# Degree sums on ScalarE, an on-chip centred projection and a VectorE MLP norm in a four-layer graph kernel

### What does this kernel compute?

```python
h = relu(layernorm(x)); x = x + L0(h, adj)   # graph attention, then a GIN step with an MLP
h = relu(layernorm(x)); x = x + L1(h, adj)   # edge weights softmaxed over a row, two weights, a bias
h = relu(layernorm(x)); x = x + L2(h, adj)   # Chebyshev basis of order 3 of the normalised Laplacian
h = relu(layernorm(x)); x = x + L3(h, adj)   # pair attention plus a self term

# L0, the parts that the change touches
h = x @ Wp + bp
weighted_adj = softmax(where(adj <= 0, -inf, leaky_relu(h @ a_src + (h @ a_dst).T))) * adj
h_gat = relu(layernorm(weighted_adj @ h) * gat_g + gat_b)
z = ((1 + eps) * h_gat + adj @ h_gat) @ W1 + b1
z = relu(layernorm(z) * mlp_g + mlp_b)
L0 = relu(z @ W2 + b2 + h_gat)

# L1: out + bias;  L2: d = sum(adj, axis=-1) ** -0.5, L = eye - d * adj * d
```

### What was edited?

- The degree sums come from ScalarE, which copies the row tiles of `adj` with an accumulator, and no longer from 32 TensorE matmuls. `deg_row` is spread from two f16 parts; `recip_row` and `root_row` use another PSUM bank.
- The projection weight and its bias are centred on the chip: TensorE multiplies them with `I - 1/128`. The features after attention then have a mean of zero, so `heads_gain` is one multiplication over 512 columns in place of four that subtract the mean.
- The normalised MLP values are written by VectorE (`apply`, four `tensor_scalar`) and no longer by ScalarE (four activations).
- GpSimd adds the bias of L1 to a copy of `x`; the bias matmul of L1 is gone.
- `late_feats` reads the features from the PSUM bank with a combined factor (`pair_shares`).
- All the engines' lists are in a new order. On ScalarE `adj_high1` stands behind `exp.1`, on TensorE `pair_weights` stands behind `x_turn.0`.

The core of the diff (of the lists only the first lines for GpSimd and ScalarE are shown; declarations and the packing of the inputs are left out):

```diff
 ORDER = {
     "pool": """
-        adj_low0 adj_low1 layer_weights gat_low.0 gat_low.1 l2_self.0 l2_self.1""".split(),
+        adj_low0 layer_weights adj_low1 gat_low.0 gat_low.1 l1_bias.0 l1_bias.1 l2_self.0 l2_self.1""".split(),
     "act": """
-        s_root.0 s_root.1 x_apply.0 x_apply.1 x_turn.0 counts x_turn.1 project.0 scores.0 adj_high0
-        adj_high1 exp.0 scores.1 project.1 exp.1 degrees deg_row heads_root.0 edge_exp gat_out.0
-        recip_row heads_root.1 gin.0 root_row gat_out.1 f_root.0 gin.1 edge_high mlp_apply.0 att_0
-        mlp_turn.0 f_root.1 att_1 mlp_apply.1 att_2 m_root.0 mlp_turn.1 att_3 l1_apply.0 l1_high.0
...
+        s_root.0 s_root.1 x_apply.0 x_apply.1 x_turn.0 counts x_turn.1 scores.0 adj_high0 project.0
+        exp.0 project.1 scores.1 exp.1 adj_high1 heads_root.0 degrees gat_out.0 edge_exp heads_root.1
+        degree_root gin.0 recip_row deg_row gat_out.1 f_root.0 root_row gin.1 edge_high mlp_turn.0 att_0
+        f_root.1 att_1 m_root.0 att_2 mlp_turn.1 att_3 l1_apply.0 l1_high.0 att_own m_root.1 off.0
...
                                fill=0.0, base=0, channel_multiplier=1)
             pool.memset(eps_col[:], LN_EPS).then_inc(S["consts"], 1)
             pool.memset(four[:], -4.0)
+            pool.memset(most[:], 1.0 - 1.0 / P).then_inc(S["pool_chain"], 1)
             pool.memset(unsplit[:], 1.0 / SPLIT)
             pool.affine_select(out=ident16[:], in_=ones16[:], pattern=[[-1, P]], compare_op=ALU.is_equal,
                                fill=0.0, base=0, channel_multiplier=1)
             pool.affine_select(out=tri[:], in_=ones16[:], pattern=[[1, P]], compare_op=ALU.is_gt,
                                fill=0.0, base=0, channel_multiplier=-1)
+            chained += 1
+            pool.wait_ge(S["pool_chain"], chained)
+            pool.affine_select(out=centre[:], in_=most[:], pattern=[[-1, P]], compare_op=ALU.is_equal,
+                               fill=-1.0 / P, base=0, channel_multiplier=1)
             pool.affine_select(out=not_last[:], in_=ones[:, 0:1], pattern=[[0, 1]], compare_op=ALU.is_gt,
                                fill=0.0, base=E - 1, channel_multiplier=-1)
             pool.iota(kcol1[:], pattern=[[0, 1]], base=1, channel_multiplier=1,
...
                     pool.wait_ge(S["g_hg"], q + 1)
                     pool.wait_ge(S["g_hi"], q + 1)
                     pool.tensor_tensor(g_hl[:, q, 1], g_hg[:, q], g_hl[:, q, 0], ALU.subtract).then_inc(S["g_lo"], 1)
+                elif name == "l1_bias":
+
+                    pool.wait_ge(S["x1_done"], q + 1)
+                    pool.wait_ge(S["rows_loaded"], 16)
+                    pool.tensor_tensor(x_b[:, q], x_all[:, q],
+                                       rows[:, R_L1].unsqueeze(1).broadcast_to([P, T, P]), ALU.add).then_inc(
+                        S["x1_biased"], 1)
                 elif name == "l2_self":
 
                     pool.wait_ge(S["n_hT"], q + 1)
                                        accum_out=small[:, K_CNT, t:t + 1]).then_inc(S["counted"], 1)
                 elif name == "degrees":
 
+                    for t in range(T):
+                        act.wait_ge(S[f"adj_n{t}_loaded"], 16)
+                        ins = act.activation(scratch[:, t], adj_n[:, t], ACT.Copy, accum_out=small[:, K_DEG, t:t + 1])
+                    ins.then_inc(S["deg_made"], 1)
+                elif name == "degree_root":
                     act.wait_ge(S["deg_made"], 1)
-                    guess(small[:, K_G0], prep0[:, DEG], small[:, K_G1], 0.0).then_inc(S["deg_guess"], 1)
+                    guess(small[:, K_G0], small[:, K_DEG], small[:, K_G1], 0.0).then_inc(S["deg_guess"], 1)
                 elif name == "edge_exp":
 
                     act.wait_ge(S["e_negmax"], 1)
...
                 elif name == "x_turn":
                     act.wait_ge(S["s_turned"], q + 1)
                     act.activation(s_fT[:, q], bank_a[q][:], ACT.Relu).then_inc(S["s_fT"], 1)
-                elif name == "mlp_apply":
-                    act.wait_ge(S["f_nb"], q + 1)
-                    for t in range(T):
-                        ins = act.activation(y["f"][:, q, t], bank_c[q][:, t * P:(t + 1) * P], ACT.Identity,
-                                             scale=rstd["f"][:, q, 1, t:t + 1], bias=rstd["f"][:, q, 2, t:t + 1])
-                    ins.then_inc(S["f_y"], 1)
                 elif name in ("x_apply", "l1_apply", "l2_apply", "l3_apply"):
                     apply(q, {"x_apply": "s", "l1_apply": "m", "l2_apply": "n", "l3_apply": "p"}[name])
                 elif name == "project":
...
                 elif name == "pair_weights":
                     dve.wait_ge(S["pair_made"], 1)
                     dve.tensor_copy(score_w[:, P + 2:], prep1[:, P + 2:2 * (P + 2)]).then_inc(S["pair_weights"], 1)
+                elif name == "centre":
+
+                    dve.wait_ge(S["centred"], 1)
+                    dve.tensor_copy(w_p[:], bank_c[1][:, 0:P])
+                    dve.tensor_copy(bias[B_P:B_P + 1], bank_c[1][B_P:B_P + 1, P:2 * P]).then_inc(S["w_p"], 1)
                 elif name == "biases":
 
+                    dve.wait_ge(S["w_p"], 1)
                     dve.wait_ge(S["biases_loaded"], 16)
                     done(dve.tensor_scalar(bias_hl[0:BIASES], bias[0:BIASES], SPLIT, None, ALU.mult), "bias_high")
                 elif name == "bias_low":
...
                                              op1=ALU.subtract)
                     dve.tensor_copy(bias_hl[2 * QUADRANT:2 * QUADRANT + BIASES], bias[0:BIASES]).then_inc(
                         S["biases"], 1)
-                elif name == "degree_sums":
+                elif name == "degree_high":
...
                         S["g_var"], 1)
                 elif name == "heads_gain":
 
+                    dve.wait_ge(S["g_heads"], q + 1)
                     dve.wait_ge(S["rows_loaded"], 16)
-                    after(f"g_mv.{q}")
-                    for t in range(T):
-                        ins = dve.scalar_tensor_tensor(out=y["g"][:, q, t], in0=bank_a[q][:, t * P:(t + 1) * P],
-                                                       scalar=mv["g"][:, q, t, 0:1], in1=rows[:, R_GG],
-                                                       op0=ALU.subtract, op1=ALU.mult)
-                    done(ins, f"g_gain.{q}")
+                    done(dve.tensor_tensor(y["g"][:, q], tiled(bank_a[q][:]),
+                                           rows[:, R_GG].unsqueeze(1).broadcast_to([P, T, P]), ALU.mult), f"g_gain.{q}")
                 elif name == "heads_root":
                     dve.wait_ge(S["g_guess"], q + 1)
                     r = rstd["g"][:, q]
@@ -934,14 +954,14 @@
                     halves_of(q, "f", lambda t: bank_c[q][:, t * P:(t + 1) * P])
                 elif name == "mlp_join":
                     join(q, "f")
-                elif name == "mlp_shift":
-                    shift(q, "f")
+                elif name == "mlp_apply":
+                    apply(q, "f", lambda t: bank_c[q][:, t * P:(t + 1) * P])
                 elif name == "mlp_out":
                     dve.wait_ge(S["g_out"], q + 1)
-                    done(dve.scalar_tensor_tensor(out=x_all[:, q], in0=tiled(bank_b[q][:]), scalar=0.0,
-                                                  in1=x_all[:, q], op0=ALU.max, op1=ALU.add), f"x1.{q}")
+                    dve.scalar_tensor_tensor(out=x_all[:, q], in0=tiled(bank_b[q][:]), scalar=0.0, in1=x_all[:, q],
+                                             op0=ALU.max, op1=ALU.add).then_inc(S["x1_done"], 1)
                 elif name == "l1_stats":
-                    after(f"x1.{q}")
+                    dve.wait_ge(S["x1_done"], q + 1)
                     halves_of(q, "m", lambda t: x_all[:, q, t])
                 elif name == "l1_join":
                     join(q, "m")
@@ -961,7 +981,8 @@
                                              op0=ALU.max, op1=ALU.mult).then_inc(S["m_own"], 1)
                 elif name == "l1_out":
                     dve.wait_ge(S["m_mix"], q + 1)
-                    dve.tensor_tensor(x_all[:, q], tiled(bank_b[q][:]), x_all[:, q], ALU.add).then_inc(
+                    dve.wait_ge(S["x1_biased"], q + 1)
+                    dve.tensor_tensor(x_all[:, q], tiled(bank_b[q][:]), x_b[:, q], ALU.add).then_inc(
                         S["x2_done"], 1)
                 elif name == "l2_stats":
                     dve.wait_ge(S["x2_done"], q + 1)
...
                 elif name == "pair_share":
                     dve.wait_ge(S["p_late"], 2 * q + 2)
                     done(dve.tensor_scalar(p_s[:, q, 6], p_s[:, q, 5], SPLIT, None, ALU.mult), f"p_share.{q}")
+                elif name == "pair_shares":
+                    after(f"p_recip_a.{q}")
+                    after(f"p_recip_b.{q}")
+                    after(f"p_share.{q}")
+                    done(dve.tensor_tensor(p_s[:, q, 11], p_s[:, q, 6], p_s[:, q, 10], ALU.mult), f"p_shares.{q}")
```

(137 more changed lines are left out.)

49 lines of the change are left out of this document (18 added, 31 removed).

### What did one profiled run look like?

One profiled execution on the slowest core, in us unless ns is written; L12 is line 12 of the kernel. 1 busy time (PEld: TensorE's weight loads), 2 busy tenths in 40 slices (PEclk: granted clock), 3 DMA queues, 4 the chain that ended last, 5 costly groups with the idle time before them and its releaser, 6 DMA issues.

```text
span 103.4 us, 2321 instructions; the slowest of 8 cores (102.0 to 103.4 us)
## 1 busy us (share of the span) xinstructions
PE 94.2 (91%) x793; PEld 72.1 (70%) x793; DVE 81.5 (79%) x379; ACT 62.2 (60%) x163; POOL 15.3 (15%) x29
## 2 busy tenths in 40 slices
PE   3999679999989999998999999999999979899960
PEld 1347358699989867675756583959958967788950
DVE  1478599989799999997599959937626967989970
ACT  3149769999928738187997462813560473689400
POOL 7600000699000040400000000050031000000000
PEclk9999999999999999999999999999999999999999
DMA  2997985000000000000000000000000000000023
GB/s 61 257 138 171 286 287 208 0 0 3 0 6 0 0 0 3 0 6 0 0 0 0 0 6 0 0 0 0 3 6 0 0 0 0 0 0 0 6 98 105
DMA packets 2180, 4.27 MB, mean 41 GB/s; under 512 B 373, under 2 KB 1146, under 8 KB 2042
## 3 DMA queue, kind: packets, MB, share of 16 engines
q1 hardware_dynamic: 1882, 3.94, 13.9%
q10 hardware_dynamic: 288, 0.20, 0.9%
HBM read 3.61 MB, written 0.52 MB: 40 GB/s over the span
## 4 chain that ended last, share of the span: by engine, by line
PE 48%; DVE 26%; DMA 9%; ACT 9%; issue 3%; SPq 2%
PE bank L1220 9%; DMA adj_n<-adj_rows 9%; PE bank L1285 4%; PE bank L1237 4%; PE bank L1361 3%; PE bank L1409 3%; PE bank L1084 3%; PE bank L1226 3%; PE bank L1227 3%; ACT att_t L419 2%; DVE g_y L913 2%; PE bank L1242 2%; DVE g_pt L889 2%; PE bank L1278 2%; ACT s_t L532 2%
## 5 line engine op out<-in xcount | busy, mean ns | idle before, releaser
L1084 PE MATMUL bank<-ones 128*128 128x512 f16 x33 | 10.3, 459 | 1.6 <-POOL eps_col L313 1.6
L1084 PEld LDWEIGHTS bank<-ones 128*128 128x128 f16 x33 | 3.7, 118 | 6.4 <-issue 3.6
L1285 PE MATMUL bank<-s_h,g_pt 128*128 128x128 f32 x64 | 7.6, 276 | 0.0
L364 POOL TENSOR_TENSOR s_t<-s_e,deg_row 128x512 f32<-128x512 f32 x2 | 2.7, 1352 | 32.6 <-ACT s_e L502 32.6
L1285 PEld LDWEIGHTS bank<-s_h,g_pt 128*128 128x128 f32 x64 | 7.3, 192 | 0.0
L1220 PEld LDWEIGHTS bank<-w,s_e 128*128 128x128 f32 x48 | 6.1, 191 | 1.2 <-issue 0.5
L1220 PE MATMUL bank<-w,s_e 128*128 128x128 f32 x48 | 6.6, 281 | 0.1
L342 POOL TENSOR_TENSOR adj_hl<-adj_t,adj_hl 128x1024 f16<-128x1024 f32 x2 | 4.3, 2186 | 14.8 <-ACT adj_hl L393 14.8
L1226 PE MATMUL bank<-adj_hl,s_e 128*128 128x512 f16 x16 | 6.1, 379 | 0.0
L1227 PE MATMUL bank<-adj_hl,s_e 128*128 128x512 f16 x16 | 6.1, 379 | 0.0
L474 ACT ACTIVATE s_e<-s_e,s_s 128x512 f32<-128x512 f32 x8 | 5.7, 710 | 0.2 <-DVE s_s L883 0.2
(11 more groups left out here) (308 smaller groups left out, 271.8 us busy)
## 6 DMA issues: line engine op xcount, KB each, us to landing
adj_n<-adj_rows SPq DMA_DIRECT2D x4, 256.0 KB, 8.9
adj_t<-adj_cols SPq DMA_DIRECT2D x1, 1024.0 KB, 11.2
w<-weights SPq DMA_DIRECT2D x1, 576.0 KB, 12.2
x_all<-x SPq DMA_DIRECT2D x2, 256.0 KB, 3.7
out<-x_all SPq DMA_DIRECT2D x4, 128.0 KB, 1.9
w<-weights ACTq DMA_DIRECT2D x1, 192.0 KB, 4.5
rows<-vectors SPq DMA_DIRECT2D x1, 192.0 KB, 9.5
cols<-columns ACTq DMA_DIRECT2D x1, 4.0 KB, 3.2
```

The source lines that it names most:

```text
L1084: pe.matmul(b[:], ones16[:], ones16[:].unsqueeze(1).broadcast_to([P, T, P]), start=True, stop=True)
L1285: ins = pe.matmul(bank_a[q][:, t * P:(t + 1) * P], g_pt[:, q, j, t * P:(t + 1) * P], s_h1[:, q, j], start=(j == 0), stop=(j == T - 1))
```

### How fast was the old version?

| what | value |
|---|---|
| median of 3 runs | 105.25 us (104.7 to 112.25) |
| the profiled execution's own time | 105.27 us |
| its span, slowest core | 103.4 us |
| spans of the 8 cores | 102.0 to 103.4 us |
| TensorE matmul busy | 94.2 us (91%) |
| VectorE busy | 81.5 us (79%) |
| ScalarE busy | 62.2 us (60%) |
| GpSimd busy | 15.3 us (15%) |
| chain that ended last | PE 48%, DVE 26%, DMA 9%, ACT 9%, issue 3%, SPq 2% |

### What was predicted before the run?

It took ScalarE, then VectorE, then ScalarE as successive bounds, with TensorE later on the chain; 1.0 - 0.2 + 0.8 + 0.4 = 2.0 us off 105.25 gave about 103.2 us, range 101.5 to 105.0 us.

### What happened to the run time?

New time over old: 0.9853, so faster.

The changed kernel takes 103.48 us (median of 4 runs, 103.46 to 103.50) against 105.19 us for the kernel before (median of 4). The ratio is 0.9853, with a 95% interval of 0.982 to 0.989, so it is faster by 1.5%, or 1.5 us (105.19 x 0.0147), and stays just within 2%. The ratios leave disturbed runs out; a disturbed run is why one run of before took 112.25 us.

What follows compares the result with a forecast made beforehand.

Steps and rivals of the forecast that it cites:

- the half: Before the first exponentials on ScalarE: one half of the matrix's high part moves behind both sets, about 1.0 of 1.99 us.
- the degree matmuls: Start of the kernel: these matmuls leave TensorE's chain, priced at 0.78 us.
- What held the start of the kernel before: Up to the first exponentials: ScalarE is in the way, making both halves of the high part first, 1.99 us.
- The earlier start of VectorE's stage: Before 28.8 us: of 1.8 us gained ahead of this stage only 1.0 us counted, VectorE being nearly full there too.
- VectorE's stage: From 28.8 to 47.6 us: VectorE is the bound, busy 18.35 of 18.80 us; even or 0.2 us longer.
- The MLP norm of element 0: From 28.8 to 47.6 us: its normalised values come onto VectorE, at about 1.1 us for four tiles from PSUM.
- the cheaper gain step: From 28.8 to 47.6 us, on VectorE: falls from 1.13 to some 0.7 us for each element, 0.9 us off.
- ScalarE's stage: From 47.6 to 56.0 us: element 1's MLP activations (1.40 us) leave ScalarE, VectorE fills up, about 0.8 us kept.
- The L1 bias: In L1 on TensorE: the bias matmul goes twice, 0.22 us each, 0.4 us off.
- The part behind the turn of L2: In the last stage, with TensorE on the chain nearly without a gap: stays as it is.
- The prediction's way to a slower kernel: Full VectorE takes over 2.2 us of MLP work, returns 0.9 us, loses its earlier start: 106.2 us; slower by over 2%: 0.07.
- The degree copies on ScalarE: From 28.8 to 47.6 us: they fall where ScalarE is busy 10.83 of 18.80 us and should cost nothing.

### Why was the prediction right, and which of its terms were off?

The time came out as predicted, 103.48 us against 103.2 us (101.5 to 105.0 us). The accounts of VectorE's and ScalarE's stages hold; that of the start does not hold as it was told, and some of the closeness is luck, as errors cancelled. The main cause of the gain is the start of the kernel: the degree sums moved to ScalarE, and the second half of the matrix's f16 split moved behind the exponentials. VectorE's first feature statistics start 1.64 us earlier, of 1.99 us at the end (timelines). With the half and the degree matmuls both put back the kernel took 105.06 us, the time of the kernel before within the interval; with the half alone put back before the exponentials it took 104.72 us, 1.2 us more than the changed kernel, of which about 0.4 us is VectorE held up beside GpSimd, a cost that neither the kernel before nor the changed kernel has.

- **What held the start of the kernel before.** The prediction said that ScalarE was in the way, with both halves (1.99 us) ahead of the exponentials. The chain of waits of the kernel before shows TensorE's own list instead, on all eight cores: the matmuls for the pair weights (0.78 us), the transposes (2.01 us without a pause) and the degree matmuls (0.78 us). ScalarE's list sets the start only in the changed kernel, after the pair weights had moved ahead. The prediction did not price that move, and its 1.0 us for the half (0.87 us measured) could, by this chain, come out only because the move came with it. No run put the pair weights back alone; an estimate from the lengths in the traces is 0.7 us.
- **The earlier start of VectorE's stage: 1.0 us predicted, 1.64 us in the traces.** This is the term that was mis-sized most. The half and the degree matmuls were priced at 1.0 and 0.78 us, but only 1.0 of the 1.8 us was counted, since VectorE was taken to be nearly full before that stage and unable to start sooner. From the last edge operation to the first feature statistics it had been busy 14.70 of 15.87 us and was busy 13.84 of 14.06 us after the change: it had 1.2 us of waits to give up, and its list there got 0.9 us shorter. Put back one by one, the half delayed the first feature matmul by 0.87 us and the degree matmuls by 0.79 us more, near their prices.
- **VectorE's stage: 0.2 us longer predicted, 0.6 us in the traces** (18.85 us before, 19.45 us after). The MLP norm of element 0 was priced at 1.1 us and took 1.36 us; the cheaper gain step was priced at 0.9 us off and gave 0.7 us when it alone was undone (103.93 us timed, 0.4 us more; 0.69 us in the timelines). That VectorE is the bound was right: what was added to it came through to the end.
- **ScalarE's stage, 0.8 us off predicted, 0.85 us in the traces.** With the MLP norm of element 1 alone put back on ScalarE the kernel took 104.59 us, 0.8 us more. The price (1.40 us leaves ScalarE, VectorE fills up) was right, and VectorE is now the full engine there, 7.31 of 7.59 us.
- **The L1 bias, 0.4 us off predicted, about 0.2 us.** The two stretches between the turns of L1 and the turn of L2 are 0.36 us shorter, but with the bias matmuls alone put back the end was only 0.22 us later in the timelines, and 0.1 us by the time, which is within its interval. For element 1 TensorE now waits for VectorE at that point, so the freed 0.22 us turned in part into a wait. Another 0.11 us is lost between the turns of the two elements in L2; with the bias matmuls put back it was gone; why is open.
- **The part behind the turn of L2, unchanged in the prediction, 0.26 us longer.** 0.11 us of it is the one just named. The other 0.14 us arises between the turns of the two elements in L3. The mask of the late edges moved in VectorE's list to the gap before the last output of L2. The timeline of the changed kernel shows that the gap is too small by a little (ScalarE's first two activations of L523 are the operand of L1011):

```profile
81.95 1.13 DVE L816 TENSOR_SCALAR late_mask<-adj_t,small 128x256 f16<-128x256 f32 x4
82.20 1.14 ACT L523 ACTIVATE g_pt<-bank,small 128x128 f32<-128x128 f32 x4 [1.07 <-PE bank L1405]
...
83.00 0.41 DVE L1011 TENSOR_TENSOR x_all<-g_pt,x_all 128x256 f32<-128x256 f32 x1
```

The addition (L1011) starts with the end of the mask, not with the half-way point of the activations. That is read from the trace, and that it makes the 0.14 us is not shown: no run undid it.

In the stages of the traces the errors ran both ways and cancelled: the start gave 0.64 us more than predicted, VectorE's stage cost 0.4 us more and the part behind the turn of L2 0.26 us more. That the sum of 2.0 us is the 1.99 us of the timelines is luck to that extent; the timed runs show 1.5 us, within 2%, to which the prediction had given a little less chance (0.45) than to a larger gain (0.48). The prediction's way to a slower kernel, in which VectorE's added MLP work uses up the earlier start, came true only in part, 0.6 us of it. The degree copies on ScalarE cost nothing that shows: they ran from 29.87 us to 32.4 us, and ScalarE's next step waited 1.29 us for VectorE after them.

### What carries over to other kernels?

Ask what a piece of work forces on the others, not only what it costs itself. The degree matmuls took 0.78 us of TensorE, and at their place in its list they also forced another engine to prepare their operand, 1.0 us, in front of the exponentials; summing the rows from the loaded matrix removed both.

Read from the chain of waits which engine holds a stage before pricing what stands in another engine's list. Here the conversion moved on ScalarE could, by that chain, give its 0.9 us only because TensorE's list, which held that stage, was relieved of 0.78 us at the same place.

In a kernel of fixed lists, moving a step between engines pays where the giver is the bound and the taker has its free time at that same place. The same norm was worth 0.8 us when moved off ScalarE for one element; for the other the kernel without the move took 103.82 us against 103.48 us with it, a difference within the intervals.

When a stage starts earlier, check whether the next engine's list got shorter too before counting the gain as lost.

### What did the runs show of the hardware that was not expected?

VectorE and GpSimd hold each other up, even in tiny operations. In the changed kernel an operation on four columns took 1.25 us, as long as the GpSimd operation that began 0.04 us before it, and its like a moment later took 0.17 us (timeline):

```profile
74.94 1.27 POOL L379 TENSOR_TENSOR s_t<-s_e,deg_row 128x512 f32<-128x512 f32 x1 [7.64 <-ACT s_e L516]
74.98 1.25 DVE L804 TENSOR_SCALAR late_neg<-cnt 128x4 f32<-128x4 f32 x1
...
76.33 0.17 DVE L808 TENSOR_SCALAR small<-cnt 128x4 f32<-128x4 f32 x1
```

With the second half of the f16 split put back before the exponentials, four VectorE operations with two SBUF inputs fell beside GpSimd's and took 1.61 us in place of 1.13 us on each of the eight cores; with the degree matmuls put back too, where less of GpSimd's work fell beside them, they took 1.41 us. The effect goes the other way too: GpSimd's bias addition took 1.27 us with element 0 and 1.64 us with element 1, where a VectorE operation of 128x512 with two SBUF inputs had begun 0.16 us before it. Not everything was held: VectorE's products with one PSUM input took 2.48 us for four with GpSimd's second subtraction beside them, as in the kernel before (2.46 us for the same element).

The Trainium skill, page "SBUF — State Buffer", section "Who interferes with whom", says that the two engines share one pair of ports, that a VectorE instruction with two SBUF inputs or in a two-port mode contends for it while one with at most one SBUF input outside those modes does not, and that beside a two-port instruction whoever issues first holds the pair and the other "fully blocks". The four operations with two SBUF inputs agree (1.61 us against 1.13 us), and so does the free run of the products with a PSUM input. The four-column operation has one SBUF input, so by that page it must be in a two-port mode, which the trace does not name; its 1.25 us against 0.17 us agrees with the blocking.

Two costs of the moved work: a row sum of 512 columns by a ScalarE copy with an accumulator took 0.61 us and a 0.19 us read, one every 0.61 us; and VectorE's norm of four tiles from PSUM took 1.36 us, where the four-tile gain step from PSUM, by another operation, had taken 1.13 us.
